# Two bias additions on GpSimd move inside the attention steps of layer 1

**Profile.** One profiled execution on the slowest core, in us unless ns is written; L12 is line 12 of the kernel. 1 busy time (PEld: TensorE's weight loads), 2 busy tenths in 40 slices (PEclk: granted clock), 3 DMA queues, 4 the chain that ended last, 5 costly groups with the idle time before them and its releaser, 6 DMA issues.

```text
span 568.0 us, 9502 instructions
## 1 busy us (share of the span) xinstructions
PE 521.9 (92%) x3272; PEld 393.4 (69%) x3272; DVE 365.7 (64%) x963; ACT 332.3 (59%) x601; POOL 272.9 (48%) x287
## 2 busy tenths in 40 slices
PE   6889999999998898989999999798899998898996
PEld 6756665566543597878878888577577674577885
DVE  3787777876773468496486556966777776427242
ACT  4147777877686645635464444374577767665441
POOL 8176353343240256658957577332423223245473
PEclk9979999999999999989999999897999999999799
DMA  7200000000100022222332223000000000003122
GB/s 270 97 2 1 1 10 1 2 0 18 41 0 29 27 85 84 63 78 68 100 92 77 84 84 93 20 1 1 1 2 1 1 2 1 2 29 84 57 57 74
DMA packets 10414, 24.69 MB, mean 43 GB/s; under 512 B 1664, under 2 KB 3200, under 8 KB 10368
## 3 DMA queue, kind: packets, MB, share of 16 engines
q1 hardware_dynamic: 10368, 24.10, 13.7%
HBM read 23.04 MB, written 1.05 MB: 42 GB/s over the span
## 4 chain that ended last, share of the span: by engine, by line
PE 70%; DVE 16%; ACT 7%; issue 4%; POOL 2%; DMA 0%; DVEq 0%; ACTq 0%
PE psum L332 12%; PE psum L334 11%; PE psum L333 11%; PE psum L459 10%; PE psum L482 9%; PE psum L469 8%; PE psum L394 5%; DVE maxes L785 2%; DVE normed L720 2%; ACT probsT L1118 2%; PE psum L338 2%; DVE masked_scores L791 2%; DVE resid L987 2%; PE psum L630 1%; PE psum L446 1%
## 5 line engine op out<-in xcount | busy, mean ns | idle before, releaser
L1118 ACT ACTIVATE probsT<-psum 128x512 f32<-128x512 f32 (+3 forms) x256 | 128.7, 520 | 72.0 <-PE psum L469 70.1
L1296 POOL TENSOR_TENSOR we_lo<-stage_w,we_hi 128x768 fp32r<-128x768 f32 x46 | 85.5, 1859 | 86.8 <-ACT we_hi L1183 86.4
L459 PE MATMUL psum<-kT,qT 128*128 128x512 f32 (+3 forms) x256 | 108.5, 429 | 12.8 <-DVE maxes L791 5.4
L785 DVE TENSOR_REDUCE maxes<-psum 128x1 f32<-128x512 f32 x128 | 85.9, 686 | 31.7 <-PE psum L459 30.5
L469 PE MATMUL psum<-qT,kT 128*128 128x512 f32 (+3 forms) x256 | 96.8, 389 | 5.0 <-ACT probsT L1118 4.4
L459 PEld LDWEIGHTS psum<-kT,qT 128*128 128x128 f32 x256 | 50.1, 196 | 50.3 <-DVE maxes L785 24.3
L791 DVE CUSTOM_DVE_ANT_0 masked_scores<-psum,causal_mask 128x128 f32<-128x128 f32 (+3 forms) x128 | 60.8, 487 | 29.8 <-PE psum L459 29.0
L332 PE MATMUL psum<-xT_hi,we_hi 128*128 128x512 f32 x184 | 75.1, 408 | 0.0
L333 PE MATMUL psum<-xT_lo,we_hi 128*128 128x512 f32 x184 | 73.4, 399 | 0.0
L334 PE MATMUL psum<-xT_hi,we_lo 128*128 128x512 f32 x184 | 73.4, 399 | 0.0
L469 PEld LDWEIGHTS psum<-qT,kT 128*128 128x128 f32 x256 | 49.3, 194 | 27.8 <-ACT probsT L1118 14.1
(11 more groups left out here) (142 smaller groups left out, 1042.7 us busy)
## 6 DMA issues: line engine op xcount, KB each, us to landing
stage_w<-in_stream_w SPq DMA_DIRECT2D x46, 384.0 KB, 3.0
stage_qkv<-in_wqkv SPq DMA_DIRECT2D x2, 768.0 KB, 6.6
resid<-in_x SPq DMA_DIRECT2D x2, 512.0 KB, 5.6
out<-resid SPq DMA_DIRECT2D x8, 128.0 KB, 2.0
b_qkv<-in_bqkv SPq DMA_DIRECT2D x2, 384.0 KB, 5.5
stage_wo<-in_wo SPq DMA_DIRECT2D x2, 256.0 KB, 6.7
b_o<-in_bo SPq DMA_DIRECT2D x2, 128.0 KB, 5.7
rope_tables<-in_rope SPq DMA_DIRECT2D x1, 256.0 KB, 8.3
```

The source lines that it names most:

```text
L459: mm = pe.matmul(PS[:, BANK_S1[u % 2], 0:keys], QT[g % 2][:, h // 2, qt * P:(qt + 1) * P], KT[g % 2][:, h, 0:keys], start=True, stop=True)
L785: dve.tensor_reduce(MX[g % 2][:, h, qt:qt + 1], PS[:, BANK_S1[u % 2], 0:keys], AX.X, ALU.max).then_inc(s1_reduced, 1)
L1118: act.activation(PT[:, u % NRING, q0:SEQ], PS[:, BANK_S2[u % 2], q0:SEQ], ACT.Exp, scale=SCALE).then_inc(exp_done, 1)
L1296: pool.tensor_tensor(WE[n % WRING][1][:, :], stage_w[n % 2][:, :], WE[n % WRING][0][:, :].bitcast(F32), ALU.subtract).then_inc(we_lo, 1)
```

**Timings so far.**

| | before |
|---|---|
| median of 3 runs | 567.06 us (566.84 to 569.15) |
| the profiled execution, its own time | 569.68 us |
| its span in the trace | 568.0 us |
| mean granted TensorE clock | 0.965 of full speed |
| TensorE (PE) busy | 521.9 us, 92% |
| VectorE (DVE) busy | 365.7 us, 64% |
| ScalarE (ACT) busy | 332.3 us, 59% |
| GpSimd (POOL) busy | 272.9 us, 48% |
| chain of waits that ended last | PE 70%, DVE 16%, ACT 7%, issue 4%, POOL 2% |

**Reference program.**

```python
x = x + _L0_attn_ref(_layernorm(x), ...)
x = x + _L0_ffn_ref(_layernorm(x), ...)
x = x + _L1_attn_ref(_layernorm(x), ...)
x = x + _L1_ffn_ref(_layernorm(x), ...)

def _L1_attn_ref(x, w_qkv, b_qkv, w_proj, b_proj):
    qkv = x @ w_qkv + b_qkv
    ...                                   # 16 heads of size 16
    scores = jnp.where(causal, q @ k.T * d ** (-0.5), -jnp.inf)
    out = jax.nn.softmax(scores, axis=-1) @ v
    return out @ w_proj + b_proj
```

**Modification.**

`add_bias` of layer 1 for the first half is called behind the first `mask_probs` of step 1, where it was behind the last `mask_probs` of step 0. The call for the second half stands behind the first `mask_probs` of step 2, where it was behind the last one of step 1. Layer 0 keeps its two calls. The instructions and their waits are the same.

```diff
@@ attention_step of GpSimd @@
                 if layer and in_layer(c, 0):
                     mask_probs(m, 0)
+                    if c in (1, 2):
+                        add_bias(layer, c - 1)
                     if c == 6:
                         normalise(2 * layer + 1, 0)
                     mask_probs(m, 1)
@@
                 if c == -1:
                     normalise(2 * layer, 1)
-                if c in (0, 1):
+                if layer == 0 and c in (0, 1):
                     add_bias(layer, c)
                 if layer == 0 and c in (5, 6):
                     split_expert(c - 5)
```

**Forecast.** TensorE was taken to bound the kernel, stopping where VectorE is late with the row maxima. Idle time and clock made 8.2 us, step differences 7.9 us; 7.0 us were taken: 567.06 - 7.0 = 560.0 us, range 557.5 to 563.5.

**After the run.** Run time went down by 1.1%.

| | before | after |
|---|---|---|
| median | 568.11 us (566.84 to 569.66, 4 runs) | 562.32 us (560.89 to 563.51, 4 runs) |
| the profiled execution, its own time | 569.68 us | 563.51 us |
| its span in the trace | 568.0 us | 561.8 us |
| mean granted TensorE clock | 0.965 | 0.976 |
| PE / DVE / ACT / POOL busy | 521.9 / 365.7 / 332.3 / 272.9 us | 518.6 / 361.3 / 331.8 / 273.1 us |

The ratio of after to before is 0.9893, with a 95% interval of 0.9865 to 0.992. The kernel became 1.1% faster, 6.1 us of 568.11 by the ratio.

The account below looks back on a forecast made before the run.

Parts of the forecast that it names:

- VectorE operations between SBUF tiles are held while GpSimd works on SBUF: Ends of steps 0 and 1: VectorE's small maxima operation waits out the 2.35 us addition; TensorE idles 3.25 us in all.
- operations with an input in PSUM are not held in the new place: Between first and second mask, VectorE takes scores and projections from PSUM, expected not to be held; no size given.
- strongest rival: Addition holds VectorE in its new place too: about 1.5 us idle per step, about 566.5 us; chance 0.07 within 0.5%.
- the addition fits between GpSimd's first and second mask of a step: GpSimd idles 3.40 us there, so 2.35 us fit with about 1 us over and the second mask does not move.
- the gaps and the clock behind them make 8.2 us, or 7.9 us by the length of the steps: Steps 1 and 2: idle 3.25 us plus clock losses 3.4 and 1.6 us; or step differences 4.88 and 3.06 us.
- both slow stretches begin with the idle gap: Stretches with steps 1 and 2, 19.96 us at clock 0.83 and 18.14 us at 0.91, each start with TensorE idle.
- 7.0 of the 7.9 us reach the end: Whole kernel: 7 of 7.9 us taken as gain, because the clock may fall elsewhere once for a short while.

**Why the prediction was right, and where its sizes were off.**

**The main cause.** Two small VectorE operations on the row maxima used to be held for the whole length of an addition on GpSimd, 2.2 to 2.3 us, and TensorE, which waits for them, idled for 1.72 and 1.53 us and then ran for about 6.8 and 3.3 us at half clock. With both additions moved behind the first mask of the next step, the two pipeline steps take 29.87 us where they took 38.10 us: 8.2 us. Delaying the same maxima by three extra VectorE instructions, with both additions moved away and GpSimd idle beside the small operations, brought the two steps back to 38.25 us and the whole kernel to 569.57 us beside 569.38 us of the kernel before. That shows that late maxima are enough to cost what was lost. That an instruction of GpSimd makes them late was shown by cutting each addition into four in its old place: the operations beside it were then held for 0.62 to 0.67 us, about one piece (0.73 us), the steps took 30.85 us and the kernel 561.22 us beside 569.38 us.

**That VectorE operations between SBUF tiles are held while GpSimd works on SBUF.** Right for the two small operations on the row maxima (2.23 and 2.29 us beside the addition, 0.17 us away from it), with one limit that the pieces showed: the hold lasts for one instruction of GpSimd and not for a row of them. This is what the Trainium skill says in "SBUF — State Buffer", section "SBUF: two separate sides": the pair of ports that VectorE and GpSimd share is "an exclusive lock, not a bandwidth split", taken for a whole instruction. By that rule, cutting the addition frees VectorE after one piece, and the trace agrees: it was 0.62 us, not 2.2 us. The section of the Trainium skill names as held the VectorE instructions with two SBUF inputs (beside a GpSimd instruction that reads SBUF) or in a two-port mode, which is narrower than what was predicted. The second small operation has two SBUF inputs. The first has one, so by this rule it would have run in a two-port mode, which no row here shows.

**That operations with an input in PSUM are not held in the new place.** Right: reading the projection took 0.55 us beside the running addition, as it did everywhere before. The Trainium skill says in "SBUF — State Buffer", section "Who interferes with whom", that an instruction of VectorE with at most one input in SBUF, outside its two-port modes, does not contend with GpSimd; the 0.55 us agree. The prediction's strongest rival, that the addition holds VectorE in the new place as well and nothing is gained, rested on the opposite, and did not come about.

**That the addition fits between GpSimd's first and second mask of a step.** Right: 1.06 us of idle time are left there, "about 1 us" by the prediction, and the masks are 4.05 us apart as in a step without an addition (4.04 us).

**That the gaps and the clock behind them make 8.2 us, or 7.9 us by the length of the steps.** Right for the sum over the two steps that held an addition: 8.2 us measured. The 7.9 us took step 3, which has none, as the measure, 15.08 us; steps 1 and 2 are 0.13 to 0.16 us shorter than that. But the prediction read "both slow stretches begin with the idle gap" from one profile, and priced the half clock behind each gap as if it were fixed. It is not. In the profile with the second addition alone left in place, its gap of 1.52 us was followed by no half clock, and the step took 16.68 us. In the one with the first alone left in place, its gap of 1.73 us was followed by about 3.3 us of half clock and not 6.8 us, and the step took 18.40 us. For moving both additions this did not matter, since both gaps go; it matters for a forecast of moving one. The times of all runs, 5.2 us gained with the first addition alone moved and 2.3 us with the second alone, are nearer to the 4.88 and 3.06 us that the prediction took from the steps. A stretch is 14.93 us plus the gap plus half the time at half clock: 14.93 + 1.73 + 1.65 = 18.3 us for the 18.40 measured, and for the first step of the kernel before 14.93 + 1.72 + 3.4 = 20.05 us for 19.96 measured. That sum holds within 0.25 us in every profile in which one of the two small operations was late; the time at half clock in it varies.

**That 7.0 of the 7.9 us reach the end, as the clock may fall once elsewhere.** Right within what was measured, and the term that was least well founded. Forecast 560.0 us from 567.06, 7.0 us less. Measured 6.1 us less by the ratio in the first comparison (0.9893, 0.9865 to 0.992) and 7.6 us less in a second one (0.9866, 0.9833 to 0.99); the forecast lies between. The medians of the changed kernel, 562.32 and 561.77 us, are above 560.0 us also because the kernel before was at 568.11 and 569.42 us in those comparisons and not at 567.06. In the first pair of profiles 8.2 us were gained in the steps, 2.7 us lost ahead of them and 0.7 us gained after them, 6.2 us in all. Of the 2.7 us, 1.1 us arose in the 56 transposes of the identity with which the kernel opens to keep TensorE busy; they ran longer at the slow one of their two paces (9.27 us and not 7.96 us), and 1.4 us between the first projection and the first addition of layer 0, where the clock fell at about 16 us for some 3 us and had not fallen before. The second profile of the changed kernel had the slow opening again (9.14 us), but not that fall, and reached the last mask of step 0 1.9 us later than the kernel before. So the reason given for taking 0.9 us off, one short fall of the clock elsewhere, has a counterpart in one profile, but the size was a guess: in the two pairs of profiles 2.0 and 1.5 us of the 8.2 us did not reach the end (spans 6.2 and 6.7 us shorter). That the forecast lies between the two comparisons is in part luck. No instruction differs ahead of the change; why the opening is slower in some profiles is open.

**What to carry to other kernels.**

When a tiny VectorE operation takes microseconds in a trace, look at what GpSimd was running: if it ends when that instruction ends, what is left of GpSimd's instruction is the cost, and the instruction can be moved to where VectorE reads PSUM, or cut into pieces (cut in its old place it gained as much here as far as the intervals tell, 0.988 and 0.9893). Place long GpSimd instructions by what VectorE does at that moment, and not only by GpSimd's own idle time. A gap of TensorE can cost more than its length, because the clock may fall behind it; take that part as a range when you forecast, not as a fixed price, and do not read it from one profile.

**What was not expected of the hardware.**

The same kind of gap brought very different amounts of half clock, in one profile each:

| kernel, step | TensorE's gap | at half clock behind it | stretch |
|---|---|---|---|
| before, step 1 | 1.72 us | about 6.8 us | 19.96 us |
| late maxima, step 1 | 1.85 us | about 6.8 us | 20.04 us |
| second addition moved, step 1 | 1.73 us | about 3.3 us | 18.40 us |
| before, step 2 | 1.53 us | about 3.3 us | 18.14 us |
| late maxima, step 2 | 1.58 us | about 3.3 us | 18.21 us |
| first addition moved, step 2 | 1.52 us | none | 16.68 us |

The time at half clock is worked out from the mean granted clock of the stretch: a loss of 0.17 of 19.96 us at level 0.50 is 2 x 0.17 x 19.96 = 6.8 us. The two levels are 2.4 GHz and 1.2 GHz. TensorE did the same work ahead of the gap in both rows of step 1 that differ by a factor of two (1.72 and 1.73 us), so the gap alone does not set the amount. What does was not tried, and with one profile each it is not known how much of this varies from run to run of one kernel.

The Trainium skill, in "TensorE: Matmul & The Clock Gate", section "What's actually happening", has the same two levels, 1.2 and 2.4 GHz, and adds that the number of slow matmuls at the start of a kernel varies from run to run. The rows agree with the levels (0.50 and 1.00, and nothing between them that lasted), and show variation in the middle of a kernel as well: 0 to 6.8 us behind gaps of 1.52 to 1.85 us.
